# Reading the next slot's expert numbers in two pieces on TensorE

**Profiler page.** One profiled execution on the slowest core, in us unless ns is written; L12 is line 12 of the kernel. 1 busy time (PEld: TensorE's weight loads), 2 busy tenths in 40 slices (PEclk: granted clock), 3 DMA queues, 4 the chain that ended last, 5 costly groups with the idle time before them and its releaser, 6 DMA issues.

```text
span 1549.9 us, 44389 instructions
## 1 busy us (share of the span) xinstructions
PE 1247.9 (81%) x13752; PEld 1078.7 (70%) x13753; DVE 1199.9 (77%) x3621; ACT 739.0 (48%) x1472; POOL 681.5 (44%) x616
## 2 busy tenths in 40 slices
PE   2873666666766643999999999999999999999665
PEld 1342444454544433999999999999999999999654
DVE  5469999988999976888888888888887777777543
ACT  1373555645555631555555555555554444444333
POOL 0036556554656562444444444444444444444200
PEclk9975756665656655999999999999999999999866
DMA  6021232333333211221111111111111111111399
GB/s 174 30 79 58 103 103 104 101 107 99 104 101 106 85 68 37 63 71 53 48 46 45 47 46 46 45 46 48 46 45 44 38 35 38 42 40 32 114 396 358
DMA packets 94498, 127.65 MB, mean 82 GB/s; under 512 B 17178, under 2 KB 65586, under 8 KB 94456
## 3 DMA queue, kind: packets, MB, share of 16 engines
q1 hardware_dynamic: 64248, 72.00, 15.2%
q0 software_dynamic: 17280, 34.13, 6.1%
q10 hardware_dynamic: 12928, 20.97, 3.7%
HBM read 57.42 MB, written 54.65 MB: 72 GB/s over the span
## 4 chain that ended last, share of the span: by engine, by line
PE 66%; DVE 14%; issue 7%; ACT 6%; DMA 5%; POOL 1%; DVEq 1%; SPq 1%; ACTq 0%; POOLq 0%
PE banks L598 8%; PE banks L597 8%; PE banks L596 8%; PE banks L588 8%; PE banks L589 8%; PE banks L590 8%; DMA arena<-expert_out 4%; PE banks L520 3%; DVE arena L799 3%; PE banks L534 3%; ACT arena L707 2%; PE banks L550 2%; ACT arena L690 2%; DVE small L799 1%; PE banks L611 1%
## 5 line engine op out<-in xcount | busy, mean ns | idle before, releaser
L1206 POOL DMA_INDIRECT expert_out<-arena x284 | 387.2, 1363 | 472.6 <-DVE arena L802 424.7
L596 PE MATMUL banks<-weights,arena 128*128 x2272 | 399.9, 219 | 0.0
L598 PE MATMUL banks<-weights,arena 128*128 x2272 | 399.9, 219 | 0.0
L597 PE MATMUL banks<-weights,arena 128*128 x2272 | 399.9, 219 | 0.0
L1185 POOL DMA_INDIRECT sorted_rows<-arena,pos x256 | 261.8, 1023 | 291.4 <-issue 158.6
L799 DVE TENSOR_TENSOR arena<-arena 128x1024 f16<-128x1024 f32 (+2 forms) x325 | 363.0, 1117 | 11.0
L752 ACT ACTIVATE arena<-banks 128x1024 f32<-128x1024 f32 x284 | 290.8, 1024 | 127.6 <-PE banks L590 127.0
L588 PE MATMUL banks<-arena,weights 128*128 128x256 f16 (+1 forms) x1504 | 336.2, 247 | 0.0
L589 PE MATMUL banks<-arena,weights 128*128 128x256 f16 (+1 forms) x1504 | 336.1, 247 | 0.0
L590 PE MATMUL banks<-arena,weights 128*128 128x256 f16 (+1 forms) x1504 | 336.0, 247 | 0.0
L1127 DVE CAST arena<-arena 128x1024 f16<-128x1024 f32 x284 | 201.0, 708 | 136.4 <-ACT arena L752 136.4
(11 more groups left out here) (142 smaller groups left out, 1843.9 us busy)
## 6 DMA issues: line engine op xcount, KB each, us to landing
arena<-sorted_rows SPq DMA_DIRECT2D x284, 66.0 KB
arena<-in_x SPq DMA_DIRECT2D x32, 512.0 KB, 3.8
residual<-arena SPq DMA_DIRECT2D x32, 512.0 KB, 3.0
arena<-expert_out SPq DMA_DIRECT2D x32, 512.0 KB, 6.7
out<-arena ACTq DMA_DIRECT2D x32, 512.0 KB, 6.0
expert_out<-arena POOLq DMA_INDIRECT x284
residual<-in_L_ffn_W ACTq DMA_DIRECT2D x8, 512.0 KB, 10.0
sorted_rows<-arena,pos POOLq DMA_INDIRECT x256
```

The lines of the kernel that those rows point to most:

```text
L596: pe.matmul(o, a, hi, start=False, stop=False, skip_group_check=True)
L597: pe.matmul(o, b, hi, start=False, stop=False, skip_group_check=True)
L598: return pe.matmul(o, a, lo, start=False, stop=c == FC - 1, skip_group_check=True)
L1206: pool.indirect_dma_start(tokens_dram[:, :], bass.IndirectOffsetOnAxis(ap=row_in[s][:, n, TOKEN:TOKEN + 1].bitcast(U32), axis=0), expert_o ...
```

**Old kernel.**

- time, median of 3 (lowest to highest): 1550.99 us (1549.6 to 1552.32)
- profiled execution: its time, its span: 1551.72 us, 1549.9 us
- TensorE matmul busy: 1247.9 us, 81% of the span
- VectorE, ScalarE, GpSimd busy: 1199.9, 739.0, 681.5 us
- the chain that ended last, by engine: TensorE 66%, VectorE 14%, issue 7%, ScalarE 6%, DMA 5%

**Reference program.**

```python
# x: (32, 128, 32, 32) -> a per-pixel gate over the 128 channels, with a residual,
# then a mixture of experts (8 experts, top 2) over 32768 tokens of 128 channels
x = x + _L0_conv_ref(_ln_c(x), w1, b1, w2, b2)      # x * sigmoid(w2 . relu(w1 * mean_c(x) + b1) + b2)
t = _to_tokens(x)
t = t + _L0_ffn_ref(_ln_t(t), ...)
x = _from_tokens(t, x)

def _L0_ffn_ref(x, Wr, br, ln_g, ln_b, W1, b1, W2, b2):
    probs = softmax(x @ Wr + br)
    top_p, top_idx = top_k(probs, 2)
    weights = top_p / top_p.sum(-1)
    xn = layernorm(x)
    # per expert e: gelu((xn * ln_g[e] + ln_b[e]) @ W1[e] + b1[e]) @ W2[e] + b2[e],  128 -> 512 -> 128
    return sum over the two chosen experts of weight * expert(xn)
```

**Modification.** The load and the four shifts for the next slot move from behind layer 1 to between layer 1's two experts (after m = 0). The four masks stay between layer 1 and layer 2. No instruction is added or taken away.

```diff
-            def read_experts(i, s):
+            def load_experts(i, s):
                 packed = pe.value_load(table[0:1, bass.ds(i * ENTRY + (s // UNROLL * ENTRY + s % UNROLL), 1)])
                 for n in range(HALVES):
                     for m in range(2):
                         pe.reg_alu(chosen[s % 3][n][m], packed, EXPERT_DIGIT[n][m], ALU.arith_shift_left)
+
+            def mask_experts(s):
                 for n in range(HALVES):
                     for m in range(2):
                         pe.reg_alu(chosen[s % 3][n][m], chosen[s % 3][n][m], (E - 1) * EXPERT_BYTES, ALU.bitwise_and)
...
-            def layer1(i, s, paired):
+            def layer1(i, s, paired, load_next):
...
                     mm.then_inc(h_ready, 1)
+                    if m == 0 and load_next:
+                        load_experts(i, s + 1)
...
-                    layer1(i, s, paired)
+                    layer1(i, s, paired, not (last and s == slots - 1))
                     if not (last and s == slots - 1):
-                        read_experts(i, s + 1)
+                        mask_experts(s + 1)
...
-            read_experts(0, 0)
+            load_experts(0, 0)
+            mask_experts(0)
```

**Forecast.** TensorE was taken to bound the expert part. About 0.14 us saved a slot, with perhaps 0.03 us showing, gave net 0.11 to 0.15 us in 45 slots: about 6 us, forecast 1545 us, range 1534 to 1552 us.

**Effect.** The kernel now needs 1.1% less time.

The kernel takes 1534.4 us after the change (median of 4, 1534.13 to 1534.67) against 1550.65 us before (median of 4): a ratio of 0.9894, 95% interval 0.9877 to 0.9911, which is 14 to 19 us less. The forecast was 1545 us, about 6 us less; the direction and the place were right, the size was not.

The account below looks back on a forecast made before the run.

Parts of the forecast that it names:

- the paired rounds have nothing to win: Paired rounds of the expert part: TensorE busy 539.29 of 540 us, register work hidden behind queued matmuls, no gain.
- the loss that can be reached: Where experts are read, unpaired rounds: 36 looped slots at 0.50 us and 9 straight at 0.36 us, 21 us.
- the lead is limited and full again at each border: Unpaired slots: TensorE's stream leads its matmuls by a queue-limited amount, refilled every slot; a stall loses only the excess.
- The rival: Unpaired rounds: stream itself the limit, two stalls each show a part, 0.1 us more a slot, about 1555 us; slower: 0.09.
- the price of a register operation: TensorE's stream at the expert reads: 0.02 to 0.035 us for one register operation, so five save about 0.14 us.
- which operations leave the stall: Load's stall, now between the two experts: shorter by four masks and one addition, about 0.14 us saved.
- the second piece: Masks with layer 2's nine additions, ahead of layer 2: should hide nearly, perhaps 0.03 us showing.
- the range: Whole kernel: expected time between 1534 and 1552 us around the forecast of 1545 us.
- the case that the load is short and both pieces hide: Unpaired slots: if the load is short beside the register work, both pieces hide and up to 21 us go.

**Why the prediction was right about the place and the direction, and too small in its sum.**

The main cause of the measured 16 us: the four masks stood with the load and the shifts in one stall of TensorE's instruction stream, each register operation costs about 0.1 us there, and a stall loses TensorE only what exceeds the lead, the time for which the matmuls already queued keep it busy (17 matmuls, 0.93 us). This counts in the unpaired rounds, whose matmuls have 128 columns: 36 slots of two tiles in hardware loops, 9 in straight code. Split in two, the read exceeds the lead by 0.20 us in a looped unpaired slot instead of 0.52 us. The gaps between starts account for 14.6 us of the 16. With the masks put back beside the load and the shifts, between the experts, that loss was 0.59 us and the kernel took 1551.52 us, against 1547.97 us for the kernel before on the same chip; with the masks moved elsewhere and nothing put between the experts, the loss was 0.13 us and the kernel took 1533.86 us.

- **Right: the paired rounds have nothing to win.** TensorE was busy for 539.29 of 540 us there and is for 540.00 of 540 us. There layer 1's matmuls have 256 columns and start 0.11 us apart, so the 17 queued matmuls last 1.84 us, longer than the stall of 1.51 us that the unpaired rounds show.
- **Right: the loss that can be reached.** The forecast counted 21 us in 45 unpaired slots; the distances between starts, added up, give 22.4 us.
- **Right: the lead is limited and full again at each border.** The rival was a stream that is itself the limit, with two stalls each showing a part, about 1555 us. The whole read lost 0.52 us in its old place and 0.59 us between the experts, with one more register addition beside it, and 17 matmuls were queued ahead of it in both places; the sum of register work, which no kernel here lessened, doesn't set the time. The Trainium skill, "Perfetto Trace Analysis", section "Sequencer Loop", says that a sequencer pushes engine instructions into a queue and executes control instructions itself; the traces agree, as TensorE starts 17 queued matmuls behind the start of the read's first instruction and loses nothing at borders with only two address instructions (distance 0.06 us).
- **Wrong: the price of a register operation.** The forecast took 0.02 to 0.035 us, so 0.14 us for "four masks and one addition". That came from a stretch of 0.74 us read as 26 matmul and weight-load instructions and nine additions. The 13 matmuls fill it by themselves (13 x 0.056 = 0.73 us), and the built program has two instructions for those nine additions, so the stretch said next to nothing about a register operation. Measured: four masks more in the stall between the experts lengthened it by 0.384 us, and four fewer ahead of layer 2 shortened it by 0.395 us, 0.096 and 0.099 us each; the trace has 0.093 us from the start of one to the next, in the median.
- **Wrong in its make-up: which operations leave the stall.** Not four masks and one addition, but four masks less one addition for a wait's value that already stood between the experts. The net was 0.32 us in each of 36 looped slots (0.58 to 0.26 us in mean distance). In the nine straight slots, where the wait's value needs no addition, about 0.34 us: together 36 x 0.32 + 9 x 0.34 = 14.6 us, where the forecast had 6 us.
- **Wrong, and small: the second piece.** 0.03 us a slot was expected to show ahead of layer 2. The distance there is 0.06 us in all 45 slots: four masks and two address instructions hide.
- **Held by little: the range.** The measured 1534.4 us lies just inside the stated 1534 to 1552 us. Up to 21 us were allowed for the case that the load is short and both pieces hide, and that is not what happened: the piece between the experts still shows 0.20 us in a looped slot.

The prices add up. From the kernel with the load alone between the experts (0.03 us lost ahead of layer 2, with eight register operations) to the kernel before (0.52 us, the same eight with the load) the load and its index cost about 0.5 us (0.48 us in the trace, from the start of the index's instruction to that of the first shift). Then load and four masks or shifts give 0.5 + 0.03 - 4 x 0.1 = 0.13 us, measured 0.13 us; with the wait's addition 0.23 us, measured 0.20 us. So of a stall of 1.51 us the eight shifts and masks were the largest part (0.76 us, the two address instructions 0.26 us), and the change took away half of the eight.

The change left 7.7 us. With the load alone between the experts and all shifts and masks ahead of layer 2 the loss was 1.5 us in all, 20.9 us less than before, and the kernel took 1527.15 us, 20.8 us less than the 1547.97 us of the kernel before on that chip.

The lead is 17 matmuls with their weight loads, 0.93 us, in every looped unpaired slot of the kernels before and after and of the three kernels of the experiments. The Trainium skill, "Advanced Engine Details and Errata", section "Engine Queue Depths", gives 64 entries for TensorE; with a weight load for every matmul and 0.056 us between starts, an estimate from that page is 32 x 0.056 = 1.8 us. The traces show about half of it, and the measurement decides. Not settled: what limits the lead to 17 matmuls.

**What to carry to other kernels.**

Where TensorE's gaps are put down to issue, list the instructions that the stream executes between the two matmuls in the built program, not the calls in the source, and price them: here about 0.1 us for a register operation and 0.5 us for a load with its index. The length that the profile records for a register operation (0.032 us here) is not its price; the distance to the next start is. A stall costs only what exceeds the matmuls in the queue (0.93 us here), so spread the register work over several borders, each under the lead, rather than shorten it; a border where other register work or a loop's jump already stands has less room. Read the lost time from the distances between starts: the idle column hid 0.16 us of each gap here.

**What the runs showed that was not expected.**

- One register shift or mask of TensorE's stream costs nearly two 128-column matmuls: 0.096 and 0.099 us against 0.056 us between starts. The Trainium skill, "TensorE: Matmul & The Clock Gate", section "Wait — 56ns, not 53.3ns?", has 56 ns for that distance; the traces agree.
- A loop's end has less room than other borders: four masks behind layer 2 showed only there, with 0.09 to 0.14 us in each of 19 rounds, paired rounds among them, whose reads of the experts were hidden. The jump and its counter take about 0.5 us of the stream there, and the queue ahead is layer 2's matmuls, 0.056 us apart: again 17 of them, 0.93 us, in paired rounds too.
